# Moving products of the state-space layer to GpSimd, and reordering its last steps and the next layer's first

## What was changed

- `step_inputs` goes from VectorE to GpSimd, in all groups: 128 products of 128x512. GpSimd makes that of sequence b + 1 ahead of its square sums of sequence b.
- In the last half of the last group, `turn_context` of the first two sequences moves behind the seventh output product (that of sequence 6), and two more stand behind the half group; before, four of them stood ahead of that output. The banks that the context is turned into are dealt anew, with other waits.
- On VectorE the last half's sixth and later sequences no longer have `add_output`, `final_row`, `split_context` and `split_query_weights` between their gated steps; these come behind the half group. The low parts of the query weights go to GpSimd.
- In the first cross-attention's norm, ScalarE makes the even normed rows (scale and bias from a new small product, `shift_rows`) and VectorE the odd ones, with the low parts between them.

```diff
--- before.py
+++ after.py
@@ -173,13 +173,16 @@
 
 
 
-    def __init__(self, nc, X, ident, held, hi, lo, sb, sem, tag, stats=None, known=False):
+    def __init__(self, nc, X, ident, held, hi, lo, sb, sem, tag, stats=None, known=False, shared=False):
         _, B, _ = X.shape
         self.nc, self.X, self.ident, self.hi, self.lo = nc, X, ident, hi, lo
 
         self.known = known
         self.stats = sb(tag + "stats", [P, B * 6]) if stats is None and not known else stats
         self.mv, self.power, self.rstd = held.mv, held.power, held.rstd
+        self.shift = held.low
+        self.shift_done, self.odd_done, self.even_done = (sem(tag + n) for n in ("shift", "odd", "even"))
+        self.shared = shared
         self.stats_done, self.mv_done, self.pow_done, self.rstd_done, self.rows_done, self.turned, self.high_done, self.low_done = (
             sem(tag + n) for n in ("stats", "mv", "pow", "rstd", "rows", "turned", "high", "low"))
 
@@ -217,6 +220,40 @@
         dve.wait_ge(self.high_done, b + 1)
         self.nc.vector.tensor_tensor(self.lo[:, :, cols], self.banks[b % len(self.banks)], self.hi[:, :, cols].bitcast(F32),
                                      ALU.subtract).then_inc(self.low_done, 1)
+
+    def shift_rows(self, dve):
+
+        self.nc.vector.scalar_tensor_tensor(out=self.shift[:], in0=self.mv[:, :, 0], scalar=-1.0, in1=self.rstd[:],
+                                            op0=ALU.mult, op1=ALU.mult).then_inc(self.shift_done, 1)
+
+    def odd_rows(self, dve):
+
+        _, B, _ = self.X.shape
+        for b in range(B):
+            if b % 2 == 0:
+                for odd in ((1, 3) if b == 0 else (b + 3,)):
+                    if odd < B:
+                        if odd >= 4:
+                            dve.wait_ge(self.turned, odd - 3)
+                        self.row(dve, odd, self.odd_done)
+            self.low(dve, b)
+
+    def even_rows_and_highs(self, act):
+
+        _, B, _ = self.X.shape
+        act.wait_ge(self.shift_done, 1)
+        for b in range(B):
+            if b % 2 == 0:
+                for even in ((0, 2) if b == 0 else (b + 2,)):
+                    if even < B:
+                        if even >= 4:
+                            act.wait_ge(self.turned, even - 3)
+                        self.nc.scalar.activation(self.normed[even % 4], self.X[:, even, :], ACT.Identity,
+                                                  scale=self.rstd[:, even:even + 1],
+                                                  bias=self.shift[:, even:even + 1]).then_inc(self.even_done, 1)
+            act.wait_ge(self.turned, b + 1)
+            self.nc.scalar.activation(self.hi[:, :, b * P:(b + 1) * P], self.banks[b % len(self.banks)],
+                                      ACT.Copy).then_inc(self.high_done, 1)
 
     def rows(self, dve):
 
@@ -237,7 +274,10 @@
         _, _, D = self.X.shape
         NB = len(self.banks)
         for b in sequences:
-            pe.wait_ge(self.rows_done, b + 1)
+            if self.shared:
+                pe.wait_ge(self.odd_done if b % 2 else self.even_done, b // 2 + 1)
+            else:
+                pe.wait_ge(self.rows_done, b + 1)
             if b >= NB:
                 pe.wait_ge(self.low_done, b - NB + 1)
             for kt in range(D // P):
@@ -536,7 +576,7 @@
 
         q_hi, q_lo = (sb(tag + n, [P, KT, T], F32R) for n in ("q_hi", "q_lo"))
         qk = sb(tag + "qk", [P, QK])
-        norm = TokenNorm(nc, X, ident, held, q_hi, q_lo, sb, sem, tag + "ln_", stats=qk[:, GD:GD + 6 * B], known=layer == 0)
+        norm = TokenNorm(nc, X, ident, held, q_hi, q_lo, sb, sem, tag + "ln_", stats=qk[:, GD:GD + 6 * B], known=layer == 0, shared=layer == 0)
 
         wq_hi, wq_lo = ([first, sb(tag + n, [P, KT, GD], F32R)]
                         for first, n in ((held.wide_hi, "wq_hi"), (held.wide_lo, "wq_lo")))
@@ -913,7 +953,10 @@
                         nc.scalar.activation(raw_a[:], codes, ACT.Copy).then_inc(s_deq, 1)
 
                 split_weights(first_pieces, 0, None)
-                norm.high(act)
+                if layer == 0:
+                    norm.even_rows_and_highs(act)
+                else:
+                    norm.high(act)
                 run_steps(act, step)
 
             @block.gpsimd
@@ -1109,7 +1152,11 @@
                 if layer == 1:
                     norm.statistics(dve)
                     split_weights(first_pieces)
-                norm.rows(dve)
+                if layer == 0:
+                    norm.shift_rows(dve)
+                    norm.odd_rows(dve)
+                else:
+                    norm.rows(dve)
                 dve.wait_ge(s_const, 16 * NCONST)
                 run_steps(dve, step)
 
@@ -1627,7 +1674,8 @@
         s_ct = [sem(f"mb_sct{i}") for i in range(4)]
         s_ctT, s_cthi, s_ctlo, s_rawq, s_qhi, s_qlo = (sem("mb_s" + n) for n in ("ctT", "cthi", "ctlo", "rawq", "qhi", "qlo"))
         row_statistics = RowStatistics(nc, X, held, stats, sem, "mb_s")
-        ct_banks = [ps_x[0][:], ps_x[1][:]] * 3 + [ps_s[:, 4 * i:4 * i + 4, :].rearrange("p h t -> p (h t)") for i in range(2)]
+        ct_banks = [ps_x[0][:], ps_x[1][:]] + [ps_s[:, 4 * i:4 * i + 4, :].rearrange("p h t -> p (h t)") for i in range(2)]
+        ct_banks += [ps_w[0][:], ps_w[1][:], ps_x[0][:], ps_x[1][:]]
 
         def groups(eng, group):
 
@@ -1772,6 +1820,19 @@
                 nc.gpsimd.memset(eps[:], RMS_EPS).then_inc(s_pad, 1)
                 pool.wait_ge(s_pad, 3)
                 steps()
+                def step_inputs(g, hf, b):
+
+                    heads_of = bass.ds((2 * g + hf) * HB, HB)
+                    if b == 0:
+                        pool.wait_ge(s_hid, 2 * (g * FT + (hf + 1) * FH))
+                    rows = hid[:, b, :].rearrange("p (h d) -> p h d", d=PH)
+                    nc.gpsimd.tensor_tensor(rows, rows, over(dt[:, b, heads_of], 2, PH), ALU.mult).then_inc(s_hdt, 1)
+
+                def split_query_weights(c):
+                    pool.wait_ge(s_qhi, c + 1)
+                    nc.gpsimd.tensor_tensor(held.wide_lo[:, c], held.raw_a[:, c], held.wide_hi[:, c].bitcast(F32),
+                                            ALU.subtract).then_inc(s_qlo, 1)
+
                 def sum_squares(g, hf, b):
 
                     m = (2 * g + hf) * B + b
@@ -1793,18 +1854,32 @@
                     nc.gpsimd.tensor_tensor(rms[:, b:b + 1], rms[:, b:b + 1], power[:], ALU.pow).then_inc(s_rms, 1)
 
                 def group(g, first, last):
+                    if first:
+                        pool.wait_ge(s_dpool, 11)
+                    step_inputs(g, 0, 0)
                     for b in range(B):
+                        if b + 1 < B:
+                            step_inputs(g, 0, b + 1)
                         sum_squares(g, 0, b)
+                    step_inputs(g, 1, 0)
                     for b in range(B):
+                        if b + 1 < B:
+                            step_inputs(g, 1, b + 1)
+                        if last and b == B - 1:
+                            split_query_weights(0)
+                            split_query_weights(1)
                         sum_squares(g, 1, b)
                         if b >= 2:
                             root_mean_square(g, b - 2)
-                        if last and b >= 4:
+                        if last and 4 <= b < B - 1:
                             row_statistics.factor(pool, b - 4)
                     root_mean_square(g, B - 2)
+                    if last:
+                        split_query_weights(2)
                     root_mean_square(g, B - 1)
                     if last:
-                        for b in range(B - 4, B):
+                        split_query_weights(3)
+                        for b in range(B - 5, B):
                             row_statistics.factor(pool, b)
 
                 groups(pool, group)
@@ -1946,10 +2021,12 @@
                     pe.wait_ge(s_ct[b % 4], 16 * (b // 4 + 1))
                     if b == 0:
                         pe.wait_ge(s_gate, 2 * G * B)
+                    elif b == 2:
+                        pe.wait_ge(s_neg, 2 * G * B)
+                    elif b == 4:
+                        pe.wait_ge(s_yadd, 2 * G * B)
                     elif b >= 6:
-                        pe.wait_ge(s_neg, 2 * G * B)
-                    elif b >= 2:
-                        pe.wait_ge(s_ctlo, b - 1)
+                        pe.wait_ge(s_ctlo, b - 5)
                     for c in range(KT):
                         last = nc.tensor.transpose(ct_banks[b][:, c * P:(c + 1) * P], ct_rows[b % 4][:, c * P:(c + 1) * P], ident[:])
                     last.then_inc(s_ctT, 1)
@@ -2002,13 +2079,14 @@
                         if b == 7 and not last_of_all:
                             project(g1, f0, 1, hf1)
                             turn_weights(g1, "x", f1)
-                        if last_of_all and b >= 6:
-                            turn_context(2 * b - 12)
```

(55 more changed lines are left out.)

## The computation

```python
def _layernorm(x, axis=-1, eps=1e-05):
    m = jnp.mean(x, axis=axis, keepdims=True)
    v = jnp.var(x, axis=axis, keepdims=True)
    return (x - m) / jnp.sqrt(v + eps)
...
    h = x * jax.lax.rsqrt(jnp.mean(x * x, axis=-1, keepdims=True) + EPS) * norm_w
    proj = jnp.einsum('bsd,od->bso', h, in_proj_w)
    gate = proj[..., :D_INNER]
    ...
    hid_dt = hid * dt[..., None]
    ...
    A_cs = jnp.cumsum(Ac, axis=-1)
    L = jnp.exp(segsum(Ac))
    M = jnp.einsum('bcihn,bcjhn->bcijh', Ch, Bh) * jnp.transpose(L, (0, 2, 3, 4, 1))
    Y_diag = jnp.einsum('bcijh,bcjhp->bcihp', M, hc)
    ...
    y = (Y_diag + Y_off).reshape(b, S, H_M, P_M)[:, :s] + D_res
    yg = y * jax.nn.silu(gate)
    ygr = yg.reshape(b, s, G_M, gsz)
    ygr = ygr * jax.lax.rsqrt(jnp.mean(ygr * ygr, axis=-1, keepdims=True) + EPS)
    y = ygr.reshape(b, s, D_INNER) * gnorm_w
    out = jnp.einsum('bsd,od->bso', y, out_proj_w)
    return residual + out
...
    x = x + _L0_attn_ref(_layernorm(x, axis=-1), L0_attn_norm_w, ...)
    x = x + _L0_xattn_ref(_layernorm(x, axis=-1), ctx_4096, ctx_4096, ...)
```

## Baseline

| what | value |
|---|---|
| time, median of 3 runs | 3491.49 us (3489.55 to 3496.37) |
| profiled execution: its own time, span | 3493.24 us, 3491.5 us |
| mean granted TensorE clock | 0.968 |
| busy in the span: TensorE (PE), VectorE (DVE), ScalarE (ACT), GpSimd (POOL) | 93%, 70%, 56%, 22% |
| from 130 to 1620 us (the loop of the state-space layer), 1490 us: PE, DVE, ACT, POOL busy | 1445.75, 1086.39, 1036.69, 260.17 us |
| from 1700 to 1730 us (its last steps), 30 us: the same, and PE's clock | 23.28, 26.79, 17.18, 14.13 us, 0.91 |
| from 1730 to 1750 us, 20 us: the same, and PE's clock | 10.38, 13.57, 3.64, 7.95 us, 0.76 |
| from 1750 to 1785 us (first steps of the cross-attention), 35 us: the same, and PE's clock | 25.86, 24.32, 12.43, 17.07 us, 0.88 |

### Its profile

How to read it: one execution, slowest core, us unless ns; L and a number is a source line. 1 busy time by engine, 2 the same in 40 slices (tenths; PEclk the granted TensorE clock), 3 DMA queues, 4 the chain that set the end, 5 groups by cost and what they waited for, 6 DMA issues and landing times. The chain is left out here.

```text
span 3491.5 us, 60136 instructions
## 1 busy us (share of the span) xinstructions
PE 3248.2 (93%) x20044; PEld 2732.8 (78%) x20044; DVE 2448.4 (70%) x4323; ACT 1966.4 (56%) x4210; POOL 778.6 (22%) x847
## 2 busy tenths in 40 slices
PE   5799999999999999999889999997799799999995
PEld 4688878888887888888778888885577588888884
DVE  5577777777777777777777777778666466666665
ACT  5476767767676776767634444443466344444441
POOL 3112121111212111121333333323110122222221
PEclk8899999999999999999999999998899799999998
DMA  2211111111111111111111010000100100001101
GB/s 69 63 40 39 40 34 35 31 43 40 40 40 34 34 31 43 40 39 40 45 57 31 31 50 31 31 17 4 50 0 0 51 31 31 31 31 32 42 1 46
DMA packets 112409, 123.94 MB, mean 35 GB/s; under 512 B 10373, under 2 KB 68122, under 8 KB 112106
## 3 DMA queue, kind: packets, MB, share of 16 engines
q1 hardware_dynamic: 112106, 120.04, 11.3%
HBM read 113.72 MB, written 6.29 MB: 34 GB/s over the span
## 5 line engine op out<-in xcount | busy, mean ns | idle before, releaser
L2252 DVE SCALAR_TENSOR_TENSOR mb_conv<-mb_padded,mb_conv_w,mb_conv 128x512 f32<-128x512 f32 x480 | 372.8, 779 | 103.6 <-ACT mb_conv L2072 61.7
L1779 POOL TENSOR_TENSOR mb_squares<-mb_squares 128x256 f32<-128x256 f32 x128 | 136.0, 1063 | 1216.4 <-ACT mb_squares L2123 1216.4
L258 PE MATMUL mb_ps_x<-held_ctx_hi,held_wide_hi 128*128 128x256 f32 x1024 | 302.0, 295 | 11.9 <-ACT mb_gate L2102 11.9
L259 PE MATMUL mb_ps_x<-held_ctx_lo,held_wide_hi 128*128 128x256 f32 x1024 | 289.8, 283 | 0.0
L260 PE MATMUL mb_ps_x<-held_ctx_hi,held_wide_lo 128*128 128x256 f32 x1024 | 289.6, 283 | 0.0
L258 PE MATMUL mb_ps_x<-held_ctx_hi,mb_wx_hi 128*128 128x512 f32 x640 | 267.3, 418 | 2.6 <-ACT mb_conv L2072 1.2
L881 ACT ACTIVATE xa_probs<-xa_masked,xa_softmax 128x128 f32<-128x128 f32 x512 | 199.8, 391 | 123.1 <-DVE xa_softmax L1055 123.1
L260 PE MATMUL mb_ps_x<-held_ctx_hi,mb_wx_lo 128*128 128x512 f32 x640 | 253.9, 397 | 0.0
L259 PE MATMUL mb_ps_x<-held_ctx_lo,mb_wx_hi 128*128 128x512 f32 x640 | 253.6, 396 | 0.0
L874 ACT ACTIVATE xa_o_hi<-xa_ps_o 128x512 fp32r<-128x512 f32 x128 | 76.6, 599 | 313.3 <-PE xa_ps_o L260 313.2
L258 PEld LDWEIGHTS mb_ps_x<-held_ctx_hi,held_wide_hi 128*128 128x128 f32 x1024 | 196.0, 191 | 28.7 <-ACT mb_gate L2102 15.8
(11 more groups left out here) (406 smaller groups left out, 9494.5 us busy)
## 6 DMA issues: line engine op xcount, KB each, us to landing
held_raw_a<-L_attn_in_proj_w SPq DMA_DIRECT2D x144, 256.0 KB, 2.8
held_raw_kv<-L_attn_out_proj_w SPq DMA_DIRECT2D x64, 256.0 KB, 3.1
held_raw_a<-L_xattn_wq SPq DMA_DIRECT2D x8, 1024.0 KB, 5.3
held_raw_a<-L_xattn_wo SPq DMA_DIRECT2D x8, 1024.0 KB, 5.1
held_raw_a<-L_xattn_Wq SPq DMA_DIRECT2D x8, 1024.0 KB
held_raw_a<-L_xattn_Wo SPq DMA_DIRECT2D x8, 1024.0 KB, 5.3
mb_segment<-mb_sum_rows SPq DMA_DIRECT2D x256, 8.0 KB
mb_segment<-mb_sum_cols SPq DMA_DIRECT2D x256, 8.0 KB
```

Source lines behind the costliest of these rows:

```text
L258: nc.tensor.matmul(dst, a_hi, b_hi, start=first, stop=False)
L259: nc.tensor.matmul(dst, a_hi, b_lo, start=False, stop=False)
L1779: nc.gpsimd.tensor_tensor(squares[:, 0:2, :], squares[:, 0:2, :], squares[:, 2:4, :], ALU.add).then_inc(s_pair, 1)
L2252: nc.vector.scalar_tensor_tensor(out=conv[:, part, :], in0=padded[:, part, j:j + P], scalar=taps[j], in1=conv[:, part, :], op0=ALU.mult, o ...
```

## On the chip

Run time stayed within half a per cent, down by 0.17%.

The changed kernel takes 3486.40 us (median of 15 runs, 3482.47 to 3489.84) where the kernel before takes 3492.14 us (15 runs, 3488.89 to 3496.42). The ratio is 0.9983 with a 95% interval from 0.9975 to 0.9991: 5.7 us less, outside the measurement's noise but within 0.2%.

A forecast was written before the change was run, and what follows sets the result against it. TensorE was taken to bound the loop, VectorE the layer's end. The sum was 3491.5 - 7 (end) - 3 (loop), with 0 for the norm, = 3481.5 us, between 3472 and 3488 us.

The forecast's parts named there:

- The end: At the state-space layer's end: seventh output begins up to 7.3 us earlier, VectorE's chain ends about 7 us earlier.
- The loop: In the state-space loop: TensorE's weight loads wait 10.1 us for mixed decays behind VectorE's products; 3 us taken as gained.
- The norm's rows: In the first cross-attention's norm: sharing rows moves its first projection by half a microsecond either way, taken as 0.
- The strongest way to slower: GpSimd needs some 3 us for a half group's first product; TensorE waits 16 us: 3500 us; slower by over 0.2%: 0.06.

## Looking back

### Why the prediction was right in its end term and wrong about the loop

The main cause of the 5.7 us is the order at the end of the state-space layer. Before, TensorE turned four context sequences ahead of the seventh output and waited there for VectorE, so that this output began at 1730.40 though its operand was ready at 1723.11; VectorE, idle for 5.57 us until its result came, then had a chain of 14 us with the next layer's start behind it. With the turns behind the output it begins at 1723.56. With this order alone, and all of the work still on VectorE, the kernel took 3488.22 us against 3493.22 before, ratio 0.9990 (0.9981 to 1.0000), VectorE's wait of 5.57 us was gone, and the stretch from the squares of sequence 5 to the next layer went from 36.89 to 31.69 us. With the order and the query weights' low parts on GpSimd it took 3487.68 us, with all of the change but the norm's part 3488.27 us; with only the step inputs moved to GpSimd, and the order as before, 3493.16 us.

- **The end, forecast at 7 us less: right in its mechanism, measured 6.35 us less.** The forecast let the output start up to 7.3 us earlier and four splits of 0.68 us leave VectorE's chain, against as much work that falls behind it. The order alone gives 5.20 us, and moving the splits to GpSimd another 1.60 us: with order and splits, but the step inputs on VectorE, the stretch takes 30.09 us. That the sum came so near is partly luck, as its terms came out otherwise. Counted from the squares of sequence 5, the output begins 6.48 us earlier with the order alone, and it also takes 3.05 us where it took 4.98, since it runs at a granted clock of 1.00 (2.4 GHz) and not, for the most part, of 0.50 (1.2 GHz); this gain of 1.93 us was not in the forecast. Of these 8.41 us together, 3.21 go to work that falls behind.
- **The loop, forecast at 3 us less: wrong.** This is the step that failed. The forecast took 10.1 us of weight loads that waited for VectorE's mixed decays to be partly TensorE's time; 2.1 us of them stand at the layer's end. With only the 128 products moved to GpSimd the waits in the loop, from 200 to 1700 us, fell from 8.0 to 5.5 us. Yet the kernel took 3493.16 us against 3493.22, ratio 1.0000 (0.9991 to 1.0010), and TensorE was busy 1471.60 of 1500 us of the loop against 1471.37. No matmul waited for mixed decays there, before or after: the weight loads that waited did so behind matmuls that were still running. What can be seen of a gain is 0.11 to 0.14 us in each of six groups, 0.7 us in all. The time's interval by itself would just allow 3 us; that the term is too large rests on these rows. Nearly all of VectorE's 82 us there were slack.
- **The norm's rows, taken at 0 and "half a microsecond either way": a cost of 0.6 us.** From the layer's start to the first projection it takes 5.21 us with the rows shared and 4.52 to 4.65 us in the five kernels without. The first row stands on ScalarE behind two copies of weights (1.15 us) and takes 0.80 us there, where VectorE makes one in 0.54 us at once.
- **The strongest way to slower, GpSimd too slow for a half group's first product: it did not come.** GpSimd took 1.04 us for one (the forecast had 1.25 us from its other operations of that size), and the heads did not wait for it. The Trainium skill, "GPSIMD Engine Reference", section "4.1 Engine selection", has GpSimd about twice as slow as VectorE for operations with two inputs. The traces have 1.04 against 0.68 us for this product, which is 1.5 times, and 1.26 against 0.68 us for a split of the query weights, 1.9 times; the measurement decides.
- **What was not in the sum: the two engines in each other's way.** After the change the last sequence's two mixing products take 2.67 us, and 1.29 us where the step inputs stay on VectorE. One began 0.4 us behind a GpSimd product and ended 0.55 us behind it; a gating product that began 0.04 us behind a GpSimd split took 1.78 us and not 0.71. The Trainium skill, "SBUF — State Buffer", section "SBUF: two separate sides", describes it: a VectorE operation with two SBUF inputs and a GpSimd operation that reads SBUF share a port pair as an exclusive lock, and whichever begins first holds it for its whole length. The trace agrees: products of 0.68 to 0.71 us stretch to 1.53 and 1.78 us when a GpSimd operation began ahead of them. This is not new with the change: in the loop before, low-part products beside GpSimd's squares took up to 1.23 us. There VectorE has slack, and no matmul waited for them; at the end its chain is what counts. With order and splits but the step inputs on VectorE, the end is 0.45 us shorter than with the whole change: the two step inputs taken off VectorE and the low parts that now run freely save 2.05 us, and the stretched mixing and gating products cost 2.46 us. Moved alone, the step inputs shorten the end by 1.26 us though the mixing products take the same 2.67 us; VectorE still waits 5.09 us for the seventh output there.
- **Also not in the sum: TensorE's clock.** After the change TensorE waits 1.63 and 0.48 us for the stretched mixing products, is busy 1.89 of 4 us, and its granted clock falls from 1.00 to 0.63 over the next 4 us (a mixture of the levels 2.4 and 1.2 GHz), so that the seventh output runs partly at 0.63 us a matmul and not at 0.40. With the order alone the clock stays at 1.00. That the wait brought the clock down was not tested. In this profile the slower output cost nothing, as VectorE took up its result without a wait; with the norm left as before, all of that output ran at the low rate, and VectorE waited 1.03 us.

So the forecast of 10 us less was nearly twice the 5.7 us measured. Without the loop's 3 us and with the norm's 0.6 us it would have been 7 - 0.6 = 6.4 us.

What stays open: how long the lower clock lasts after such a wait. In two profiles with the same code up to the end of the layer (the whole change, and the change without the norm's part) the end stretch took 30.54 and 32.64 us. Of the 2.10 us, 1.03 are the wait for an output at a clock that came back later, and 0.95 a row's update stretched behind a GpSimd split. What sets the moment of the clock's return was not tried, and end stretches of single profiles are to be read with this spread in mind. The order was tested as a whole: what TensorE's later turns give by themselves, and what VectorE's later sums, statistics and context splits, is not separated. That the norm's part costs 0.6 us in the timed median was not shown either; it is read from the traces.

### What to carry to other kernels

Where a stage is paced by one engine, taking work off another gives next to nothing (here 82 us taken off gave at most some 0.7 us that can be seen); look for the stretch where the other engine's chain ends last, and there at the order, since one late step in a fixed order holds all behind it. A wait of weight loads counts only where TensorE's matmuls stop as well. Work moved from VectorE to GpSimd is not removed for VectorE if the two then run products on SBUF operands at the same time. Let GpSimd's operations fall where VectorE reads PSUM or waits: after the change two context splits, which read PSUM, kept their 1.28 us while a GpSimd split ran beside the second, and the row's update behind them, which reads SBUF, took 1.30 us and not 0.74. This matters most shortly before a step that TensorE waits for.

### What the runs showed of the hardware that was not expected

- Two VectorE products were stretched from about 0.7 to 1.53 and 1.78 us by GpSimd operations that began first, while over the whole kernel the median of the 256 mixing products stays at 0.685 us. The low-part products were stretched before the change already, up to 1.23 us, and less after it. The lines give the shortest, median and longest in ns, mixing after, then low parts before and after:

```profile
L2389 DVE TENSOR_TENSOR mb_mix<-mb_mix,mb_cb x256: 675/685/1530, 152.5 to 1720.7; 128x512 f32<-128x512 f32 x128
L2320 DVE TENSOR_TENSOR mb_yT_lo<-mb_yg,mb_yT_hi x128: 679/693/1232, 157.3 to 1729.1; 128x512 fp32r<-128x512 f32 x128
L2393 DVE TENSOR_TENSOR mb_yT_lo<-mb_yg,mb_yT_hi x128: 675/685/1006, 158.7 to 1727.0; 128x512 fp32r<-128x512 f32 x128
```

- The loop over the groups jitters by 0.4 to 1.8 us at a group's end from one profile to the next, with unchanged code in it; the loop's length of 1557.56 us was 1554.47 and 1557.37 us in two other kernels that share it unchanged. Differences of a few microseconds in such a loop are read within a group, not over all of it.
- A normed row of 128x512 with scale and bias per row takes ScalarE 0.80 us, where its plain copies of 128x512 take 0.60 us and VectorE's row 0.54 us.
